# A fused FFN with adapters: second half's tile loop unrolled and its transfers reordered, two reorderings in the first half

## The edit

The second half uses the same unrolled step functions as the first, with the work of the first half alone behind `h == 0`. `load_own` and the reading of the expert indices stand ahead of the second half's weights, and one store is issued per trip. ScalarE rounds the activation ahead of the constants in the first seven trips. SyncE reads the adapter indices as its first work, and ScalarE's queue issues all eight loads of the first weights and of x. The diff, cut; the same unrolling is done for GpSimd, VectorE and TensorE:

```diff
             for h in range(HALVES):
                 first = FT * h if h else None
                 if h == 0:
-                    load_w0(sp, 0)
-                    load_x0(sp, 2)
-                    load_w0(sp, 3)
-                    load_x0(sp, 3)
                     adapter = numbers(lora_idx, 0, LORAS)
                     load_a(0, adapter)
                     load_gu(1, 1, None)
...
                 else:
                     sp.wait_ge(l1_lo, (NB * h - 1) * HC)
                     load_x(h)
+                    sp.wait_ge(pe_o, HC * h)
+                    load_own(h)
+                    expert = numbers(expert_idx, h, EXPERTS)
                     load_gu(1, 1, first)
...
+                for t in range(2, FT - 1):
+                    own = FT * h + t
+                    load_gu(t + 1, (t + 1) % 2, own)
...
+                    load_b(adapter, t + 1, (t + 1) % 2, own)
+                    load_wd(t + 1, (t + 1) % 2, own)
+                    if h == 0:
                         load_const(t, t % 2, t - 1)
...
+                    elif t < 2 + HC:
+                        store(h - 1, t - 2)
+                    if FIRST_BD <= t < FIRST_BD + HC:
+                        sp.wait_ge(pe_ytr, NB * h)
+                        load_bd(adapter, t - FIRST_BD + 1)
...
-                    expert = numbers(expert_idx, h, EXPERTS)
                     sp.wait_ge(x_lo, HC * (h + 1))
                     sp.wait_ge(l1_lo, NB * h * HC)
-                    sp.wait_ge(pe_ytr, NB * h)
-                    store(h - 1)
-                    sp.wait_ge(pe_o, HC * h)
-                    load_own(h)
-                    with sp.Fori(1, PAIRS) as i:
-                        for s in range(2):
-                            f, own = i * 2 + (s + 1), i * 2 + (FT * h + s)
-                            load_gu(f, 1 - s, own)
-                            load_b(adapter, f, 1 - s, own)
-                            load_wd(f, 1 - s, own)
-                        load_bd(adapter, i)
...
@@ scalar @@
-            load_x0(act_e, 0)
-            load_w0(act_e, 1)
-            load_x0(act_e, 1)
-            load_w0(act_e, 2)
+            for c in range(HC):
+                load_w0(act_e, c)
+                load_x0(act_e, c)
...
-                    if t < KERNEL_AT:
-                        split_const(t)
-                    round_act(t, s)
+                    round_act(t0 + t, s)
+                    if h == 0 and t < KERNEL_AT:
+                        split_const(t)
...
-                    with act_e.Fori(1, PAIRS) as i:
-                        for s in range(2):
-                            step(i, s)
-                        split_bd(i)
+                for t in range(FT):
+                    step(t)
```

More of the change, by code:

```diff
@@ L245, in load_gu @@
                     sp.wait_ge(gu_lo, own)
[L246 removed]
+                sp.dma_start(raw_gu[:, s, :], w_gu[f]).then_inc(gu_in[s], 16)
             def load_b(adapter, f, s, own):
@@ L258, in load_wd @@
                     sp.wait_ge(wd_lo, own)
-                sp.dma_start(raw_wd[:, s, :], w_d[bass.ds(f, 1)].rearrange("o p n -> (o p) n")).then_inc(wd_in[s], 16)
+                sp.dma_start(raw_wd[:, s, :], w_d[f]).then_inc(wd_in[s], 16)
             def load_const(f, s, own):
@@ L263, in load_const @@
                     sp.wait_ge(c_lo, own)
-                sp.dma_start(raw_c[:, s, :], consts[bass.ds(f, 1)].rearrange("o p n -> (o p) n")).then_inc(c_in[s], 16)
+                sp.dma_start(raw_c[:, s, :], consts[f]).then_inc(c_in[s], 16)
             def load_x(h):
@@ L284, in load_bd @@
             def load_bd(adapter, trip):
-                part = bass.ds(trip * P - P, P)
+                part = row(trip - 1)
                 for b in range(NB):
@@ L291, in load_l1, with store @@
                 sp.dma_start(ring[:, b % 2, :], l1_w[bass.ds(expert[b], 1)].rearrange("o p n -> (o p) n")).then_inc(r_in[b % 2], 16)
[L293 to L296, removed]
+            def store(h, m):
+                sp.wait_ge(fin_ok, HC * h + m + 1)
+                sp.dma_start(outT[h, :, m, :], xt[:, m, :]).then_inc(out_done, 16)
             def load_part(p):
@@ L341, in _ @@
                     expert = numbers(expert_idx, h, EXPERTS)
[L342 to L351, removed]
+                for t in range(2, FT - 1):
+                    own = FT * h + t
+                    load_gu(t + 1, (t + 1) % 2, own)
+                    if h == 0 and t < 2 + PARTS:
+                        if t == 2:
+                            sp.wait_ge(x_lo, HC)
+                        if t == 1 + PARTS:
+                            sp.wait_ge(gm_lo, 1)
+                        load_part(t - 2)
+                    load_b(adapter, t + 1, (t + 1) % 2, own)
+                    load_wd(t + 1, (t + 1) % 2, own)
+                    if h == 0:
                         load_const(t, t % 2, t - 1)
@@ L356, in _ @@
                             store_beff(t - 5)
-                        if FIRST_BD <= t < FIRST_BD + HC:
-                            load_bd(adapter, t - FIRST_BD + 1)
                         if t == 7:
@@ L390, in _ @@
                     load_b(adapter, 0, 0, FT * (h + 1))
-            store(HALVES - 1)
+            for m in range(HC):
+                store(HALVES - 1, m)
             sp.wait_ge(out_done, 16 * HC * HALVES)
@@ L447, in _ @@
                     make_constants()
[L448 to L451, removed]
-                        split_const(t, t % 2)
[L453 to L457, removed]
-                        for s in range(2):
-                            split_gu(i * 2 + (FT * h + s + 1), 1 - s)
-                            split_wd(i * 2 + (FT * h + s), i * 2 + s, s)
-                    split_wd(FT * h + FT - 1, FT - 1, 0)
+                for t in range(FT):
+                    if 0 < t < FT - 1:
+                        split_gu(FT * h + t + 1, (t + 1) % 2)
+                    split_wd(FT * h + t, t, t % 2)
+                    if h == 0:
+                        split_const(t, t % 2)
                 for b in range(NB):
@@ L552, in _, with step @@
                 act_e.wait_ge(ad_in, 16 * NB * (h + 1))
[L554 to L564, removed]
-                    round_act(t, s)
                 def split_bd(i):
-                    part = bass.ds(i * P - P, P)
+                    part = row(i - 1)
                     act_e.wait_ge(bd_in, i * (16 * NB) + 16 * NB * HC * h)
                     rnd(bd_fin[:, :, part], stage[:, :, part]).then_inc(bd_hi, 1)
-                def first_step(t):
+                def step(t):
                     s, n = t % 2, (t + 1) % 2
+                    next_trip = before(h, n) + (t + 1) // 2 + 1
                     if 0 < t < FT - 1:
-                        act_e.wait_ge(up_done, t)
-                        split_gu(n, (t + 1) // 2 + 1)
-                    if FIRST_PART <= t - 1 < FIRST_PART + PARTS:
+                        act_e.wait_ge(up_done, t0 + t)
+                        split_gu(n, next_trip)
+                    if h == 0 and FIRST_PART <= t - 1 < FIRST_PART + PARTS:
                         p = t - 1 - FIRST_PART
@@ L582, in first_step @@
                         rnd(la_hl[:, HI, :], raw_part[:, p * 1024:(p + 1) * 1024]).then_inc(la_hi, 1)
-                    if FIRST_FOLD < t <= FIRST_FOLD + 2:
+                    if h == 0 and FIRST_FOLD < t <= FIRST_FOLD + 2:
                         q = t - FIRST_FOLD - 1
@@ L587, in first_step @@
                         rnd(a_eff[:, :, :, HI, q, :], turned(X)).then_inc(aeff_hi, 1)
-                    silu(t, first=t == 0)
+                    silu(t0 + t, first=h == 0 and t == 0)
                     if t < FT - 1:
-                        split_b(n, ((t + 1) // 2 + 1) * (16 * NB))
-                    if t > 1:
-                        act_e.wait_ge(down_done, t - 1)
+                        split_b(n, next_trip * (16 * NB))
+                    if t0 + t > 1:
+                        act_e.wait_ge(down_done, t0 + t - 1)
                     if t:
-                        split_wd(t, s, t // 2 + 1)
-                    if t < KERNEL_AT:
+                        split_wd(t, s, before(h, s) + t // 2 + 1)
+                    round_act(t0 + t, s)
+                    if h == 0 and t < KERNEL_AT:
                         split_const(t)
-                    round_act(t, s)
-                    if t == 2:
+                    if h == 0 and t == 2:
                         act_e.wait_ge(gm_full, 1)
                         rnd(gm[:, HI, :, :].rearrange("p n m -> p (n m)"), g_full).then_inc(gm_hi, 1)
-                    if FIRST_PART <= t - 1 < FIRST_PART + 2:
+                    if h == 0 and FIRST_PART <= t - 1 < FIRST_PART + 2:
                         q = t - 1 - FIRST_PART
@@ L604, in first_step @@
                         rnd(beff[:, q, HI, :], X[:, :]).then_inc(beff_hi, 1)
-                    if t == 5:
+                    if h == 0 and t == 5:
                         act_e.wait_ge(sh_in, 16)
```

(72 more changed lines are left out.)

10 lines of the change are left out of this document (5 added, 5 removed).

## The computation

```python
# x: (8, 128, 512) f32; itok_B_2_6, itok_B_3_7: (8,) int32
def lora_add(base, inp, A, B):            # per sequence b, rank 16, SCALE 0.5
    t = einsum('bri,bni->bnr', A[0][idx], inp)
    return base + einsum('bor,bnr->bno', B[0][idx], t) * SCALE
# conditional FFN, H = 512, F = 1376
gate = lora_add(x @ W_gate.T, x, A_gate, B_gate)
up   = lora_add(x @ W_up.T,   x, A_up,   B_up)
act  = silu(gate) * up
z    = lora_add(act @ W_down.T, act, A_down, B_down)
# soft mixture of 16 adapters of rank 32, and a shared one
A_eff = einsum('bn,nri->bri', g, lora_A);  B_eff = einsum('bn,nor->bor', g, lora_B)
x = x + z @ kernel + bias + (z @ A_eff.T) @ B_eff.T + (z @ A_sh.T) @ B_sh.T
# second block: expert matrix by index, then top-2 routing over 8 experts of rank 16
y = einsum('bsi,boi->bso', x, weight[itok_B_3_7])
p, k = top_k(softmax(y @ W_router.T), 2);  combine = scatter(p / sum(p), k)
out = x + y @ W_base.T + b_base + 2 * einsum('ner,eor->no', (y @ A.T) * combine, B)
```

## The kernel as it stood

| what | value |
|---|---|
| time, median of 3 runs (lowest, highest) | 336.12 us (334.99, 336.19) |
| the profiled execution: its own time, its span | 337.25 us, 335.4 us |
| mean granted TensorE clock | 0.989 of full |
| busy: PE, DVE, ACT, POOL | 321.4, 143.0, 152.6, 152.8 us |
| first half's tile loop on TensorE | about 27 to 122 us |
| second half's tile loop on TensorE | about 190 to 280 us, 9.2 us a tile |
| SyncE's first four transfers, issued | 0.75 to 2.62 us |
| SyncE's loads of x for the second half, issued | 150.06 to 152.06 us |
| second half's next weights (tile 1), issued; rounded by ScalarE | 152.09 us; 174.32 us |
| product of tile 0 ready for ScalarE's rounding, first half | 21.6 us |

### Profiler output for the unedited kernel

One profiled execution on the slowest core, in us unless ns is written; L12 is line 12 of the kernel. 1 busy time (PEld: TensorE's weight loads), 2 busy tenths in 40 slices (PEclk: granted clock), 3 DMA queues, 4 the chain that ended last, 5 costly groups with the idle time before them and its releaser, 6 DMA issues.

```text
span 335.4 us, 4864 instructions
## 1 busy us (share of the span) xinstructions
PE 321.4 (96%) x1608; PEld 265.7 (79%) x1608; DVE 143.0 (43%) x234; ACT 152.6 (45%) x293; POOL 152.8 (46%) x133
## 2 busy tenths in 40 slices
PE   7987999999999999989999997999999999989996
PEld 5865888888888888868888885888888888877984
DVE  0547364677434433363845403323222124154553
ACT  4546544555355337565355404444443324566320
POOL 3449654465265235854503408443434410885200
PEclk9997999999999999999999997999999999999999
DMA  6666866755985303648112892725243800460003
GB/s 188 172 212 225 284 196 229 244 167 185 152 258 185 161 0 127 202 168 283 42 73 63 201 242 73 229 69 185 78 132 110 285 25 3 141 235 3 0 2 125
DMA packets 28725, 49.91 MB, mean 149 GB/s; under 512 B 4032, under 2 KB 16320, under 8 KB 27424
## 3 DMA queue, kind: packets, MB, share of 16 engines
q1 hardware_dynamic: 27840, 46.76, 45.6%
q10 hardware_dynamic: 864, 2.88, 2.7%
HBM read 46.49 MB, written 3.15 MB: 148 GB/s over the span
## 4 chain that ended last, share of the span: by engine, by line
PE 80%; issue 6%; SPq 5%; DVE 4%; POOL 2%; DMA 1%; ACT 1%; POOLq 0%; DVEq 0%; ACTq 0%
PE ps_z L945 33%; PE ps_gate L945 18%; PE ps_up L945 18%; PE ps_td L945 5%; PE ps_x L945 5%; DVE da_hl L712 2%; POOL gu_hl L418 1%; SPq L253 1%; SPq L237 1%; DMA x_res<-in_consts 1%; DVE x_res L851 1%; DVE x_res L939 1%; ACT da_hl L475 1%; SPq L259 1%; SPq L282 1%
## 5 line engine op out<-in xcount | busy, mean ns | idle before, releaser
L418 POOL TENSOR_TENSOR gu_hl<-gu_raw,gu_hl 128x1024 fp32r<-128x1024 f32 (+1 forms) x25 | 54.9, 2198 | 58.4 <-ACT gu_hl L475 58.3
L945 PE MATMUL ps_z<-da_hl 128*128 128x512 f32 x264 | 65.8, 398 | 0.0
L945 PE MATMUL ps_gate<-x_hl,gu_hl 128*128 128x512 f32 x252 | 62.8, 399 | 2.3 <-POOL gu_hl L418 2.3
L945 PE MATMUL ps_up<-x_hl,gu_hl 128*128 128x512 f32 x252 | 61.4, 392 | 0.0
L734 DVE TENSOR_TENSOR silu_act<-ps_up,silu_act 128x512 f32<-128x512 f32 x21 | 14.5, 691 | 106.8 <-PE ps_up L945 85.9
L945 PEld LDWEIGHTS ps_z<-da_hl 128*128 128x128 f32 x264 | 50.6, 192 | 11.4
L945 PEld LDWEIGHTS ps_gate<-x_hl,gu_hl 128*128 128x128 f32 x252 | 48.0, 192 | 13.0 <-issue 2.9
L945 PEld LDWEIGHTS ps_up<-x_hl,gu_hl 128*128 128x128 f32 x252 | 45.9, 188 | 9.1
L517 ACT ACTIVATE silu_act<-ps_gate 128x512 f32<-128x512 f32 x21 | 12.5, 597 | 53.3 <-PE ps_gate L945 53.3
L418 POOL TENSOR_TENSOR ad_hl<-ad_raw,ad_hl 128x64 fp32r<-128x64 f32 x22 | 8.0, 362 | 53.9 <-ACT da_hl L475 53.9
L475 ACT ACTIVATE da_hl<-silu_act 128x512 fp32r<-128x512 f32 x22 | 13.9, 631 | 37.4 <-DVE silu_act L734 37.4
(11 more groups left out here) (175 smaller groups left out, 458.5 us busy)
## 6 DMA issues: line engine op xcount, KB each, us to landing
gu_raw<-in_w_gu SPq DMA_DIRECT2D x21, 512.0 KB, 4.3
ring<-in_l_w SPq DMA_DIRECT2D x8, 1024.0 KB, 4.9
b_raw<-in_b_gu SPq DMA_DIRECT2D x88, 64.0 KB, 3.1
wd_raw<-in_w_d SPq DMA_DIRECT2D x22, 256.0 KB, 2.8
x_res<-in_consts SPq DMA_DIRECT2D x11, 256.0 KB, 3.2
ring<-in_lora_ab SPq DMA_DIRECT2D x4, 512.0 KB, 7.2
stage<-in_b_d SPq DMA_DIRECT2D x32, 64.0 KB, 2.2
b_own<-beff_out SPq DMA_DIRECT2D x16, 128.0 KB, 5.2
```

The lines of the kernel that those rows point to most:

```text
L418: return nc.gpsimd.tensor_tensor(out_, whole, f32(hi), ALU.subtract)
L945: return nc.tensor.matmul(out_, w, m, start=start, stop=stop, skip_group_check=True)
```

## Measured

Change in run time: -2.5%.

The changed kernel takes 327.29 us, median of 5 runs (326.96 to 328.94), where the kernel before took 334.99 us beside it (333.92 to 336.19). The ratio is 0.9753, 95% interval 0.9714 to 0.9791: faster, by 7.7 us between the medians. The profiled execution took 328.94 us with a span of 327.2 us, against 335.4 us before.

What follows compares the result with a forecast made beforehand. TensorE, busy for 96% of the span, was taken to bound the kernel, so only idle stretches and slow matmuls could be won. Terms 4.0 + 1.3 + 1.5 = 6.8 us off 336.1 gave 329.3 us, range 326.0 to 332.3.

Steps and rivals of the forecast that it cites:

- Second half, forecast 4.0 us: Fourth tile's weights: moving eight effective-adapter transfers and spreading stores removes TensorE's 2.26 us stall and slow matmuls, 2.3 + 1.7 us.
- First half, order of two roundings, forecast 1.3 us: Trip 0: activation before constants ends a 3.59 us wait, but about 2 us idle plus slow matmuls follow; net about 1.3.
- Start, forecast 1.5 us: Index read ahead of four SyncE transfers brings adapter loads and followers up to 1.9 us earlier; ScalarE's eight loads cost some.
- the second stall: First half, third tile's gate: waits for GpSimd's residual behind the constants, about 2 us idle plus 1.7 us of slow matmuls.
- The feared way to the other side: Last chunk about 2 us later, second half's first weights delayed beyond slack; would end near 338 us; slower given 0.03.

## Review

### Why the prediction was right in its sum, and wrong in one of its three terms

The time was forecast at 329.3 us, 6.8 us less than before, and was 327.29 us; the medians differ by 7.7 us, and the spans of the two traces by 8.2 us. The main cause of the gain is SyncE's issue order at two places. In the second half, eight transfers that stood ahead of weights that TensorE needed cost 4.1 us. In the first half, constants and weights came late behind the index read, and TensorE stood still for 3.59 us; that part of the change is worth 4.2 us in the two traces, and most of it is the early index read. The unrolling, the largest part of the diff, is worth nothing measurable.

**Second half, forecast 4.0 us: right.** The step was that eight transfers of the effective adapter, 4.04 us of issue, stand ahead of the fourth tile's weights and make TensorE stand still for 2.26 us and run its next twelve matmuls in 4.60 us instead of 2.9. The stretch that holds them shortened from 104.80 to 100.70 us. With those eight transfers alone moved ahead, and the hardware loops kept, it took 100.71 us (time 332.72 against 336.22 us). With the loops unrolled and the order kept, it took 104.61 us (336.09 against 336.22 us). So it is the transfers, not the loop. In these runs the stall was 2.04 us with the transfers in place, and gone with them moved. Putting the four stores one to a trip added nothing: with them still in one group the stretch was as short. The four microseconds of earlier issue brought more than their own length, as the weights then needed 4.7 us from issue to rounding instead of more than 9, with no megabyte of adapter rows (eight transfers of 128 KB) ahead of them. That this traffic is what slowed the landing is the likely reading; no run parts it from the rest of the queue.

**First half, order of two roundings, forecast 1.3 us: right in its mechanism, its size not resolved.** The step was that the activation rounded ahead of the constants lets TensorE go on, but that the next gate then stalls behind GpSimd's residual of the third weight tile, with slow matmuls again. With the index read put back and only the order changed, that happened: no wait at the first down matmul, 1.82 us at the next gate, twelve matmuls in 4.37 us, and the fourth tile's gate at 39.43 us, 1.5 us earlier than the mean of four traces with the old first half. But those four scatter from 39.03 to 42.89 us. The spans of all executions, less the stretches behind that gate, which no trace shows to scatter, give 1.3 us as an estimate, from four executions against thirty-one, and the four scatter by 5 us themselves. The forecast's own numbers give 1.0 us (32.3 - 29.6 - 1.7) or 1.6 us (3.6 - 2.0), so 1.3 lay between the two.

**Start, forecast 1.5 us: this step failed.** The prediction took the early index read as a plain shift of the whole first half by at most 1.9 us, the issue time of the four transfers ahead of it, and added it to the rest. Three things were otherwise.
- The shift of SyncE's queue was 3.8 us, not 1.9: the adapter loads went from 7.66 to 3.86 us. The two index loads themselves got shorter, from 2.47 + 1.24 us to 1.09 + 0.74 us, now that no transfer of SyncE's is in flight ahead of them; that this is the reason is not shown.
- TensorE's start did not shift with it. In the changed kernel's trace its second gate came at 18.41 us against 17.03, since the last chunk of x was rounded at 12.11 us instead of 9.82; in the trace of the changed kernel with only the old order of roundings, which has the same start, the chunk was rounded at 10.52 us and the gate came at 16.81 us. With the second tile's weights held until x had landed, the chunk came at 9.46 us. So early loads of SyncE take transfer time from the loads of x on ScalarE's queue. The Trainium skill, "DMA: Bandwidth & Descriptors", section "Issuing engines are not separate DMA queues", says that transfers of all issuers run on the same 16 engines and interleave. These runs agree: the chunk came 1.1 to 2.6 us earlier without SyncE's early loads beside it.
- The gain was elsewhere: constants and third weight tile land before they are needed, so the second stall, which the prediction had left standing as a cost of 2 + 1.7 us, does not open. GpSimd's residual ended at 27.86 us, 0.17 us ahead of the gate that uses it. With the early loads held back until x had landed, it opened again (1.86 us, and twelve matmuls in 4.58 us).

So the term was sized by the wrong thing: by the issue time of four transfers, where its worth was the stall that it removes, the very stall that had been charged against the reordering. Added to the reordering, the early read brought the fourth tile's gate from 39.43 to 37.25 us in the traces, 2.2 us, and 3.6 us by the spans of all executions. Alone, with the old order of the roundings, it brought 3.3 us by those spans (4.7 us in its trace, against the mean), and that kernel took 328.86 us against 336.19 (ratio 0.9800). The forecast of 1.5 us is under all of these. For the first half as a whole 2.8 us were forecast, and the trace shows 4.2 us, the spans about 5.

So the sum came near the measured gain in part by luck: the term that failed was too small by 0.7 to 3.2 us.

The feared way to the other side, the last chunk of x 2 us late and the second half's first weights late as well, came half true: the chunk was 2.3 us late in the profiled execution, and it cost TensorE 1.4 us at the second gate. The early effective-adapter transfers cost TensorE nothing: the weights behind them were issued 3.4 us later than before (155.51 against 152.09 us), though the first half had ended 4.2 us earlier, and were rounded at 170.13 without a wait. Between issue and rounding lay 22.2 us before and 14.6 us after, where the fourth tile's weights needed 4.7 us with the eight transfers out of their way.

What stays open is the worth of the reordering once the index read is early. The two kernels' intervals overlap, and the traces have the kernel with the early read but without the reordering 1.0 us ahead at the fourth tile's gate (36.23 against 37.25 us). But the spans of all executions have it 1.6 us behind, and two of its four executions show the lower mean clock (0.995) that goes with one stretch of slow matmuls, where none of the changed kernel's five does. So the order may guard against constants that land late; a trace of such an execution was not taken. That the margin is only 0.17 us in the trace did no harm in those five, as far as the clock shows.

### What to carry to other kernels

Where TensorE is busy nearly all the time, list its few waits, and follow each to the queue that issued the late transfer: one group of transfers that nobody needs soon, standing ahead of weights that are needed, cost 4.1 us here, and moving that group alone won it back with the loop untouched. Do not size an earlier queue by the issue time that it saves: ask which stalls it removes, and whether one of them is charged to another term already. Judge a change of some microseconds by the stretch of the trace in which it acts, when the start scatters by as much from run to run. And set the traced execution beside the others by span and clock before a lesson is drawn from it: here one trace was of the slowest of five executions, another of the fastest of four.

### What the runs showed of the hardware

- In the tile loops a stall of about 2 us cost nearly twice its length. Idle stretches of 2.26, 2.04, 1.82 and 1.86 us of TensorE were followed by twelve matmuls in 4.60, 4.58, 4.37 and 4.58 us instead of 2.9: 1.5 to 1.7 us more each. After stalls of 3.13, 3.59 and 4.29 us at the first down matmul, the fourteen matmuls up to the next gate took 4.63, 4.90 and 5.57 us instead of 3.19. Two stalls cost no more than themselves. One of 1.73 us, at the start of the down matmuls with eight transfers moved, was followed by twelve in 2.93 us. One of 2.87 us in the changed kernel's first tile ended at 12.89 us, and the granted clock was 1.00 from 10 to 20 us. What parts the two kinds is not shown. The granted clock of the kernel before was 0.93 between 20 and 45 us and 0.98 between 190 and 270; of the kernel after 1.00 in both. The Trainium skill, "TensorE: Matmul & The Clock Gate", section "Part 1: The HAM clock gate", names two levels, 1.2 and 2.4 GHz; twelve matmuls in 4.60 us are a stretch partly at the lower one.

The windows view, whole core, of the kernel before and then of the kernel after (start:end and length, busy time of each engine with its count, granted clock, DMA share, GB/s):

```profile
20.00:45.00 25.00, 21.41 (x94) 17.37 (x93) 13.53 (x12) 12.65 (x22) 16.69 (x11) 0.93 0.80 256
...
190.00:270.00 80.00, 77.74 (x349) 63.93 (x348) 21.91 (x31) 29.61 (x53) 32.77 (x25) 0.98 0.53 155
```

```profile
20.00:45.00 25.00, 25.00 (x118) 20.75 (x117) 15.60 (x17) 15.28 (x28) 19.14 (x14) 1.00 0.73 234
...
190.00:270.00 80.00, 80.00 (x368) 66.30 (x368) 20.11 (x30) 29.98 (x55) 31.43 (x26) 1.00 0.43 137
```

- An index read into SyncE's registers is not a small thing, and its length varies. In the traces before and after, its first load took 2.47 and 1.09 us, its second 1.24 and 0.74 us; the first load of the later read, in mid-kernel, took 3.18 and 3.06 us. What sets the length was not tested. The chain of waits of the kernel before (start us, us, what):

```profile
2.67 2.47 SPq L237
5.16 1.24 SPq L237
```

The source view of the same line in the kernel after (ns min/median/max of the two reads in the kernel, first and last start); the first read, at 0.7 us, is the shorter one of the pointer load:

```profile
L237 SPq TENSOR_LOAD <-in_lora_idx_ptr x2: 1092/2074/3057, 0.7 to 136.1; - x2
L237 SPq TENSOR_LOAD <-in_lora_idx x2: 737/740/742, 1.9 to 139.3; - x2
```

- The same code's first half reached its fourth gate anywhere within 3.9 us (39.03 to 42.89 us in four traces), with the first constants rounded at 23.92 to 25.55 us, while the stretch from there to the second half's adapter matmuls took 133.26 to 133.30 us in all eight traces. The scatter of microseconds lay where transfers were waited for.
